# First six gathers of each layer ahead of the path for overfull tiles, and the experts' weights loaded inside layer 2

### What is the reference?

```python
# x: (6250, 768); src, dst: (106250,), sorted by dst
def gcn_conv(x, edge_index, W, b, n_nodes):
    ...
    norm = dinv[src] * dinv[dst]
    h = x @ W.T
    msg = h[src] * norm[:, None]
    out = jax.ops.segment_sum(msg, dst, num_segments=n_nodes)
    return out + b
...
x = x + gcn_conv(relu(gcn_conv(layernorm(x), W1, b1)), W2, b2)
# the expert block: soft assignment of all rows to 8 x 4 slots, two small products per expert
H = gelu(einsum('bnpd,ndh->bnph', X_tilde, W_down) + b_down)
Y_tilde = einsum('bnph,nhd->bnpd', H, W_up) + b_up
```

### Which lines change?

The overfull path gets `ynext[:, 0, :]` as its row buffer, which no engine uses at that time, so that slot 0 of `rows` is free for tile 0. POOL's call of `over_pool` moves from ahead of the sweep to behind the first batch of tile 0, the first six gathers. SP's ten loads for the expert block become a function that the sweep calls between its five written-out tiles and its loop, in layer 2 only; the wait for layer 1's stores that stood ahead of them goes, since `over_sp` has the same wait.

```diff
@@ over_pool and over_pe
-                pool.indirect_dma_start(rows[:, 0, :], None, table[l][0:ROWS, :],
+                pool.indirect_dma_start(over_rows, None, table[l][0:ROWS, :],
...
-                    m = pe.matmul(left[:, h, 0:H], over_hot[:, :], rows[:, 0, h * H:(h + 1) * H], start=True, stop=True)
+                    m = pe.matmul(left[:, h, 0:H], over_hot[:, :], over_rows[:, h * H:(h + 1) * H], start=True, stop=True)
...
+        over_rows = ynext[:, 0, :]
@@ SP
-                layer_sweep(sp, step)
-                if l == 0:
-                    for b in range(2):
-                        sp.wait_ge(L[0]["stored"][b], done_count(b, 2))
+
+                def load_experts():
                     for n in range(EXPERTS):
                         sp.dma_start(wdown[:, :, n, :], a["W_down"][n].rearrange("(k p) h -> p k h", p=P)
                                      ).then_inc(F["w_in"], 16)
                     sp.dma_start(bdown[:, :], a["b_down"]).then_inc(F["w_in"], 16)
                     sp.dma_start(bup[:, :], a["b_up"]).then_inc(F["w_in"], 16)
+                layer_sweep(sp, step, load_experts if l == 1 else None)
@@ POOL
-                over_pool(pool, l, bound, *counts)
...
+                        if known and t == 0 and r == 0:
+                            over_pool(pool, l, bound, *counts)
                 layer_sweep(pool, step, counters)
```

### What did one profiled run look like?

How to read it: one execution, slowest core, us unless ns; L and a number is a source line. 1 busy time by engine, 2 the same in 40 slices (tenths; PEclk the granted TensorE clock), 3 DMA queues, 4 the chain that set the end, 5 groups by cost and what they waited for, 6 DMA issues and landing times.

```text
span 2941.2 us, 27897 instructions
## 1 busy us (share of the span) xinstructions
PE 2258.4 (77%) x8202; PEld 1364.5 (46%) x8203; DVE 1734.6 (59%) x2241; ACT 533.3 (18%) x981; POOL 1859.9 (63%) x1854
## 2 busy tenths in 40 slices
PE   6601688888888888888848888888888888887865
PEld 6601355444555554544415555555555555453332
DVE  7714566666666666666536666666666666664033
ACT  6724011111111111111101122111111211112100
POOL 3133777777777777777647777777777777770000
PEclk9999999999989998999969999999999999988988
DMA  7559899999999999999779999999999999995578
GB/s 241 155 193 333 280 319 313 318 314 319 319 324 328 323 317 320 320 314 323 268 239 331 328 339 336 333 340 340 343 339 332 343 337 334 341 338 174 177 245 257
DMA packets 243829, 888.88 MB, mean 302 GB/s; under 512 B 64462, under 2 KB 65246, under 8 KB 243762
## 3 DMA queue, kind: packets, MB, share of 16 engines
q0 software_dynamic: 143808, 666.65, 64.9%
q1 hardware_dynamic: 72616, 180.66, 18.1%
q10 hardware_dynamic: 27360, 41.02, 3.9%
HBM read 843.39 MB, written 82.00 MB: 315 GB/s over the span
## 4 chain that ended last, share of the span: by engine, by line
PE 31%; DMA 29%; POOL 15%; issue 12%; DVE 9%; ACT 2%; ACTq 1%; SPq 0%; DVEq 0%; POOLq 0%
DMA rows<-table_layer,gidx 18%; PE work L1187 15%; POOL rows L589 15%; PE left L1171 11%; DVE acc L959 4%; DMA rows<-xnew 3%; DMA xstage<-in_x 3%; DMA out_x<-rows 2%; PE left L1224 1%; PE fixed L1145 1%; DVE agg L959 1%; DMA table_layer<-xstage 1%; ACTq L646 1%; DMA xs<-in_x 1%; ACT logits L633 1%
## 5 line engine op out<-in xcount | busy, mean ns | idle before, releaser
L589 POOL DMA_INDIRECT rows<-table_layer,gidx x1764 | 1769.2, 1003 | 547.0 <-issue 498.9
L1171 PE MATMUL left<-rows,hot 128*128 128x384 f32 x2352 | 968.0, 541 | 379.2 <-DMA rows<-table_layer,gidx 230.7
L959 DVE TENSOR_TENSOR acc<-acc,rows 128x768 f32<-128x768 f32 x980 | 944.2, 963 | 353.3 <-DMA rows<-table_layer,gidx 336.6
L1187 PE MATMUL work<-WT,aggT 128*128 128x384 f32 x2352 | 848.8, 506 | 1.8 <-ACT aggT L685 1.8
L1171 PEld LDWEIGHTS left<-rows,hot 128*128 128x128 f32 x2352 | 450.1, 204 | 715.0 <-DMA rows<-table_layer,gidx 273.7
L1187 PEld LDWEIGHTS work<-WT,aggT 128*128 128x128 f32 x2352 | 472.8, 201 | 346.5 <-issue 59.6
L697 ACT ACTIVATE xsT<-work 128x768 f32<-128x768 f32 x49 | 39.8, 811 | 802.1 <-PE work L1196 802.1
L691 ACT ACTIVATE ynext<-hid,dinv 128x768 f32<-128x768 f32 x49 | 45.8, 935 | 760.7 <-DVE hid L967 760.7
L896 DVE TENSOR_TENSOR pick_col<-slot_of,fixed 128x6 f32<-128x6 f32 x49 | 7.9, 161 | 292.8 <-PE fixed L1145 292.8
L972 DVE SCALAR_TENSOR_TENSOR xs<-work,dinv,xs 128x768 f32<-128x768 f32 x49 | 49.9, 1018 | 136.7 <-PE work L1187 136.7
L677 ACT ACTIVATE acc<-rows 128x768 f32<-128x768 f32 x98 | 79.4, 810 | 233.4 <-DVE agg L997 182.9
(11 more groups left out here) (253 smaller groups left out, 1416.3 us busy)
## 6 DMA issues: line engine op xcount, KB each, us to landing
self_row<-table_layer SPq DMA_DIRECT2D x98, 384.0 KB, 6.7
rows<-xnew SPq DMA_DIRECT2D x98, 384.0 KB, 4.0
xs<-in_x SPq DMA_DIRECT2D x78, 384.0 KB, 7.0
rows<-table_layer,gidx POOLq DMA_INDIRECT x1764, 5.6
xstage<-in_x SPq DMA_DIRECT2D x61, 384.0 KB, 5.9
table_layer<-ynext SPq DMA_DIRECT2D x49, 384.0 KB, 5.2
xnew<-xs SPq DMA_DIRECT2D x49, 384.0 KB, 5.2
out_x<-rows ACTq DMA_DIRECT2D x48, 384.0 KB, 4.7
```

The source lines that it names most:

```text
L589: pool.indirect_dma_start(rows[:, slot, :], None, table[l][0:ROWS, :], bass.IndirectOffsetOnAxis(ap=gidx[:, k % 2, slot:slot + 1], axis=0) ...
L959: dve.tensor_tensor(acc[:, :, 0:H] if n < OWN - 1 else halves(agg[:, :]), acc[:, :, 0:H], halves(row), ALU.add).then_inc(S["added"], 1)
L1171: m = pe.matmul(left[:, h, 0:H], hot[:, b, c, :], rows[:, slot, h * H:(h + 1) * H], start=c == 0, stop=c == LEFT - 1)
L1187: m = pe.matmul(work[:, h, 0:H], aggT[:, kc, :], WT[l][:, kc, h * H:(h + 1) * H], start=kc == 0, stop=kc == KC - 1)
```

### How fast was the old version?

| | us |
|---|---|
| median of 3 runs (2939.33 to 2940.09) | 2939.57 |
| the profiled execution: its own time | 2942.98 |
| the profiled execution: its span | 2941.2 |
| preparation, to the first gather of layer 1 | 301.0 |
| layer 1, first to last gather issued | 301.0 to 1455.0 |
| layer 2, first to last gather issued | 1500.4 to 2650.3 |
| POOL busy (63% of the span) | 1859.9 |
| PE busy (77% of the span) | 2258.4 |

### Faster or slower?

About level: a run takes 0.36% less time than it did.

| | us |
|---|---|
| before, median of 6 runs (2939.33 to 2940.28) | 2939.65 |
| after, median of 6 runs (2924.25 to 2932.03) | 2929.30 |
| ratio, 95% interval | 0.9964 (0.9951 to 0.9977) |
| after, the profiled execution: its own time and its span | 2928.51, 2926.8 |

The changed kernel is faster by 10.35 us, 0.36% (0.23 to 0.49%). The prediction was 2923.8 us, 15.8 us less than before: the time lies in its range, but a third of the gain is missing. It is nearer to the first rival's 2931.5 than to the forecast, so what took the third has to be found.

What follows compares the result with a forecast made beforehand. POOL's unbroken stream of gathers was taken to bound the kernel. Restarting it earlier gains 18.3 us, less 1.5 for the tile 1 wait and 1 for the expert loads: 15.8 us, giving 2923.8 us, range 2918 to 2935.

Steps and rivals of the forecast that it cites:

- first rival: Layer 2's loop: no DMA room, so the expert loads cost POOL all their 8.7 us; 2931.5 us, chance 0.16.
- the expert loads inside layer 2: Ten loads on SP behind tile 3's store, beside the gathers: price between 0 and 8.7 us, taken as 1 us.
- a stop at tile 7: Layer 2: POOL stopping at tile 7 would show the forecast wrong and point to the first or third rival.
- 30 to 48 us: Layer 2's loop: time the 2.36 MB of expert loads would take beside the gathers.
- the two loads behind them 3 us later: SP, layer 2: tile 6's self row and tile 5's residual done 3 us after the expert loads, at the near end.
- slack of 8.7 us: Layer 2: how late tile 6's self row and tile 5's residual may both be before POOL stops.
- third rival: SP's queue stands, DVE and POOL stop in layer 2: 24 us lost, chance 0.06; in part 12 to 19, chance 0.10.
- second rival: At the path, POOL's scalar loads wait until the six gathers have landed: gain 6.7 us, 2932.9 us, chance 0.07.
- W: The moment when POOL is let go before a layer's gathers, 287.1 and 1478.1 us in the kernel before.
- POOL being the later one by 3 us: At the path's gather, both layers: the index is ready 6.9 us behind W, POOL arrives 3 us after it.
- The tile-1 wait: POOL's first gather of tile 1 waits for DVE's adds: 1.1 us in layer 1, 0.4 in layer 2, sum 1.5.
- fourth rival: Self row lands 2 us later per layer, tile 1 stops POOL 3 to 4 us more in sum; 2927.5 us, chance 0.05.

Runs made afterwards that it cites:

- second profile of before: The kernel before, unchanged, profiled in another execution: one time of 2942.65 us, span 2940.9.
- second profile of the changed kernel: The changed kernel run once more, unchanged, on another chip: median 2929.26 us, ratio 0.9959 to the kernel before.
- spread form: The changed kernel with the expert loads handed out, two of eight parts behind each of steps 1 to 4 of layer 2: 2920.94 us, ratio 0.9944.
- larger rows: The changed kernel with its burst of expert loads in place, but in rows of 2304 instead of 384 bytes: 2920.87 us, ratio 0.9940.

### Why was the prediction partly right?

Accounting by POOL's stream, from SP's first load of layer 1's path to the last gather, in the second profile of before and the profile after (slot 6 comes six steps of 1.302 us behind the first gather in before):

| stretch | before | after | gain | predicted |
|---|---|---|---|---|
| to slot 6 of layer 1 | 312.07 - 291.29 = 20.8 | 304.45 - 289.67 = 14.8 | 6.0 | 5.0 |
| slot 6 to the last gather of layer 1 | 1143.5 | 1144.0 | -0.5 | -1.1 |
| to slot 6 of layer 2 | 53.8 | 39.1 | 14.7 | 13.3 |
| slot 6 to the last gather of layer 2 | 1139.8 | 1147.1 | -7.3 | -1.4 |
| sum | | | 12.9 | 15.8 |

The rest of the two spans (14.1 us apart) is the preparation, 1.6 us earlier in this execution, less 0.5 at the end. The medians, 10.35 us with an interval from 6.8 to 14.4, hold the 12.9.

**The failed term: the expert loads inside layer 2, taken at 1 us, measured at 6.9** (6.6 in the second profile of the changed kernel; by the ratios against the spread form 4.4 to 5.9). By the prediction's own sign, a stop at tile 7, it was wrong here. Its steps one by one. The 30 us at the near end of "30 to 48 us" were nearly right: SP came free after 29.9, and the last rows drained some 4 us later. The step that failed is "the two loads behind them 3 us later": DVE took the residual 14.4 us after SP came free (1630.54 to 1644.94), 1.2 to its issue and 13.2 to its landing. Two things were left out. The last rows of the burst were still in the queue then: from 1630 to 1635 the DMA view of the changed kernel counts for SP's queue (packets, MB, share)

```profile
q1 hardware_dynamic: 542, 0.25, 17.8%
```

That is some 460 bytes a packet, mostly rows of 384 bytes; in the next 5 us it is 300 packets with 0.74 MB. And the sum took SP's issue at its 8.2 us from between the layers, so that self row and residual would stand in the queue from 1628.8 on, in the time of before; they could not even be issued before the burst had nearly drained. This second omission is what told: a landing of 13 us by itself stopped nobody, since with the spread loads the same self row and residual took 11.5 and 13.4 us to land, and with the larger rows the residual 20.8. But SP had issued the residual 6 and 9 us behind the store of tile 3 there, and in the changed kernel 31.

The stop adds up as follows. The residual was 11.8 us later than the prediction had the two loads (1653.5, less the 20.4 us by which POOL's stream ran ahead of before at tile 7). Of the slack of 8.7 us, 3.2 were left by the prediction's times (1653.5 is 5.4 behind 1648.07); DVE's adds on rows that had long landed were 3.4 us quicker, from self row to the add that frees the slot 4.7 us instead of 8.1; DVE's step on the residual and POOL's release add 0.9 and 0.8. That comes to the 6.9 us.

**The third rival had the mechanism, not the size.** SP's queue did stand and DVE did stop POOL at tile 7, but the loads had more than the fifth below which it was priced: what would take the whole machine 8.7 us took 30 to 34, which is 25 to 29% of it, and they were through when POOL stopped, not hardly begun. Its 12 to 24 us were too much, the forecast's 1 us too little. The queues of the changed kernel from 1600 to 1632 us (packets, MB, share of 16 engines; q0 is the gathers, q1 SP's loads):

```profile
q0 software_dynamic: 1835, 8.68, 73.5%
q1 hardware_dynamic: 6145, 2.65, 30.8%
```

SP's queue, which holds the store of tile 3 as well, got 3.3 packets for each packet of the gathers and 0.31 of their bytes. By the rule of the Trainium skill that the prediction weighed (DMA: Bandwidth & Descriptors, section "Queues, rings and completion order") a DMA engine changes queues after a packet, which there holds some 9 to 17 descriptors; the prediction had put one row for one packet and come to a twelfth of the bytes. The trace's 0.31 is 3.7 times a twelfth: that reading of the rule fell, while its direction, a standing SP queue, is what the trace shows.

**The first rival, no room, falls** although its time (2931.5) is the nearest: larger rows and the spread form move the same bytes beside the same gathers without a stop. **The second rival falls**: POOL's scalar loads didn't wait for the gathers (as the earlier trace rows):

```profile
L233 POOLq TENSOR_LOAD <-over x2: 302/406/509, 291.6 to 1474.2; - x2
```

They ran at 291.6 and 1474.2, while the six gathers were being issued until 297 and 1479, so the 1.5 us that the forecast charged for them cost nothing. What it saved there it lost on the index: counted from W (0.8 us ahead of the first gather, 288.65 and 1470.51), over_idx was done at W + 8.6 and W + 10.0 instead of 6.9. From SP's first load to the index it took 7.6 and 8.3 us, with the gathers beside it, instead of 5.9, and SP began layer 2's path at 1472.23, W + 1.7. POOL waited for it by 1.2 and 2.6 us. The path's gather came at W + 9.5 and W + 10.9 (predicted 10.65), slot 6 at W + 15.8 and W + 17.1 (16.8). The term was right, but by two misses that cancel, not by POOL being the later one by 3 us.

**The tile-1 wait** was 0.7 and 0.6 us, for 1.1 and 0.4 predicted; in the other kernels with six ahead it went from 0.4 to 1.5. That six is just what the ring takes fits these small waits, and three and twelve are both worse; no lead between them but six was run. The fourth rival's larger wait came in none of them.

**The unpredicted rest** of about a microsecond in the turn between the layers (22.9 us from the last gather of layer 1 to the first of layer 2 with no path in between, 1.0 less than 1478.1 + 0.8 - 1455.01 before) is no more than executions differ by: in the other kernels with gathers ahead of the path the same stretch took 20.6 to 26.4 us.

### What carries over to other kernels?

A load that is far off the critical path is hidden only if what queues behind it on its issuing engine is hidden too: ask when that queue comes free, and how long the loads behind need after that, not only how many bytes are added. Many small rows hold their issuer when other traffic is heavy; fewer, larger rows or a few loads per step cost POOL nothing here. And where work is moved ahead of a chain, the lead that pays ends where the ring behind it runs out: measure a shorter and a longer lead.

### What did the runs show of the hardware that was not expected?

The time that SP takes to issue the same eight loads (6144 rows of 384 bytes) depends on what else moves: 6.9 us alone, 14.2 us beside six gathers, 23.1 to 29.4 us in the loop. Single issues of the changed kernel differ twentyfold (ns, least, median, longest):

```profile
L471 SPq DMA_DIRECT2D WT<-in_W_down x8: 427/2414/8688, 1600.7 to 1621.9; - x8
```

Two parts at a time take 1.3 us in the loop, and eight with rows of 2304 bytes 6.25 us. What in the chip holds the issue was not settled.

Alone, the small rows keep all 16 engines busy at 271 GB/s. Over the whole stretch from 1478 to 1487 us, whose first microsecond moves nothing, it is 227 GB/s (kernel before, SP's queue: packets, MB, share):

```profile
q1 hardware_dynamic: 5401, 2.04, 101.4%
```

With the larger rows beside the gathers the engines moved 403 GB/s (1610 to 1615 us; the last three numbers are PE clock, DMA share, GB/s):

```profile
1610.00:1615.00 5.00, 4.36 (x13) 2.35 (x14) 2.63 (x3) 0.00 (x0) 3.95 (x4) 1.00 1.02 403
```

So a high DMA share says little of the room that is left: 1.25 stood beside 271 GB/s, 1.02 beside 403. The Trainium skill (DMA: Bandwidth & Descriptors, section "Specifications") puts the smallest transfer that reaches line rate at 512 bytes; these rows agree with that.

POOL's queue runs its scalar loads while earlier gathers are still being issued, 5 us ahead of where the program has them.

The step between two gathers in layer 2 is 1.305 us in one execution of the kernel before and 1.302 to 1.303 in all other profiles, which makes 2.4 us of a layer: more than some of the terms argued about here. In layer 1 it is 1.305 to 1.310.
